# A layernorm whose offset becomes a bias behind W1: two passes straight from PSUM in place of three, and every engine's order laid out again

## The chip, the cores and the metric

The kernel runs on one core of a Trainium2 chip. A core has five engines with a queue each, which run in order and wait for each other by semaphores: TensorE (PE, matrix products into PSUM), VectorE (DVE), ScalarE (ACT), GpSimd (POOL) and SyncE (SP, which here issues every DMA). SBUF is the on-chip memory that all of them work in; PSUM has eight banks of 128 partitions by 512 float32, which PE writes and DVE and ACT read. The metric is the device time of one execution in microseconds (us), taken over several runs.

## The reference

The input is 8 sequences of 256 tokens with 128 features, float32. The program is a macaron: half of a feed-forward block, a state-space block, half of the feed-forward block again, each behind a layernorm.

```python
x = x + 0.5 * ffn(layernorm(x))          # 2 layers
x = x + ssm(layernorm(x))
x = x + 0.5 * ffn(layernorm(x))          # the same 2 layers again

# one layer of ffn
h = shift_token(x)                       # half of the features come from the token before
q, k, v = split(h @ wqkv)                # 8 heads of 64
q, k = rotary(l2norm(q) * qs, l2norm(k) * ks)
x = x + local_attention(q, k, v) @ wo    # windows of 64, each sees itself and the one before
h = shift_token(x)
h = (h - mean) / sqrt(var + 1e-5) * lg + lb
a, g = split(h @ w1 + b1)                # 341 each
x = x + (a * gelu(g)) @ w2 + b2
```

The scale `lg`, the offset `lb` and the bias `b1` are all different from their trivial values. `ssm` has two further norms, a scan over the tokens and a gated feed-forward part.

## The kernel before, in words

Features lie on the partitions and tokens along the free axis. A unit is 512 tokens (two sequences), so there are 4 units; each goes through 4 layers of `ffn` (two before the state-space block, two after), which makes 16 items, numbered g. Unit u of the state-space block runs between items of the two halves.

Each engine's program is a loop over 23 steps. A step calls small functions, each with the number of the item that it works on; one step holds parts of up to three items, for instance the projections of one, the scores of the one before and the feed-forward part of the one before that. The order of the calls inside a step is written out by hand in every engine's own `step`, and with it the tables `B_...` that say which PSUM bank each product uses. Where two products share a bank, PE waits for the semaphore of whoever reads the first of them; those waits stand ahead of the calls in PE's `step`.

What one item does, with the functions that the change and the prediction speak of:

- PE `project` (8 of them, c = 0 to 7: q for 0 to 3, k for 4 to 7) and `values_in` multiply by weights split into a high and a low float32r part, three matmuls per product (L250 to L252). ACT `square`, DVE `cosine` and `swap` read each projection; POOL `sine` and `rotate` (L1545, L1562 for q, L1559 for k) finish the rotary embedding. POOL does two thirds of it in SBUF.
- PE `scores` (4 tiles), DVE `masked_max` (L1256), ACT `exps` (L1010), DVE `invert_sums`, POOL `scale_probs` (L1570), PE `turn_probs` (8 transposes of 4 heads, L461), copies by ACT and DVE, PE `values_out` (L477).
- PE `out_project` (L490), DVE `add_attention_shifted` (L1276, L1277), PE `ln_center` (L497), ACT `ln_square`, PE `ln_var`, ACT `ln_log` and `ln_exp` (which leave 1/std in `r_std`), DVE `normalize` (L1293: `hn` = centred x root, from PSUM to SBUF), DVE `affine` (L1309, two passes over `hn`: `ha`, and the same rounded to float32r in `ha_hi`), POOL `affine_low` (L1577: `ha_lo` = `ha` - `ha_hi`).
- PE `gate` and `up` (3 products each, with W1 split by POOL), ACT `gelu`, DVE `gate`, PE `down`, DVE `add_ffn`.

SP's `step` loads the shifted input H of an item, moves values between partitions, and reloads `w_qk`, `w_v` and `w_1` at each change of layer. The parameters of the feed-forward part (`w_o`, `w_2`, `par`, counted by `ffn_w_loaded`) are loaded once, by `load_rest` (L278), which SP calls after the first input's two transfers.

Of the kernel before, what the change touches and what calls it, by code (L numbers as in the profile page):

```python
# [65 lines left out]
def build(nc, d):  # L66
    with ExitStack() as ctx:
# [14 lines left out]
        B_IN_TURN = 3  # L82
        B_IN_CENT = 2
        B_IN_VAR = 0
        B_P = (0, 3, 6, 0, 1, 6, 3, 7)
        B_KSUM = 6
        B_SPREAD = (7, 3, 4, 0)
        B_QSUM = 3
        B_QTURN = 3
        B_V = (3, 4, 5, 4)  # L90
        B_SCORE = ((7, 5), (0, 6), (7, 1), (7, 1))
        B_T = ((4, 4), (4, 6), (7, 5), (3, 4))
        B_PV = (0, 4, 1, 3)
        B_WO = 5
        B_CENT = 2
        B_VAR = 1
        B_G = (5, 2, 1)
        B_U = (0, 4, 0)
        B_W2 = 2
        B_S_CENT = 2  # L100
        B_S_VAR = 3
        B_S_YMS = 4
        B_S_BU = 7
        B_S_Y = 7
        B_S_XMS = 2
        B_S_GATE = (2, 5, 0)
        B_S_VAL = (0, 1, 3)
        B_S_DOWN = 1
        B_S_CENT2 = 6
        B_S_VAR2 = 2  # L110
        B_FIN = 6
# [65 lines left out]
        hn = sb("hn", [D, UNIT])  # L177
# [36 lines left out]
        f_cent, f_sq, f_var, f_ln, f_rstd, f_hn, ha_high, ha_split = sems("cent sq var ln rstd hn high split", "f_")  # L214
# [41 lines left out]
        def _(sp):  # L256
# [84 lines left out]
            def step(k):  # L341
                if 1 < k < ITEMS + 1 and (k - 1) % UNITS == 0:
                    load_qk((k - 1) // UNITS)
                if 1 < k < ITEMS + 1 and (k - 1) % UNITS == 0:
                    load_v((k - 1) // UNITS)
                load_values(k - 3)
                if 1 < k < ITEMS + 1 and (k - 1) % UNITS == 0:
                    load_1((k - 1) // UNITS)
                load_input(k - 1)
                store(k - 19)  # L350
# [7 lines left out]
        def _(pe):  # L358
# [225 lines left out]
            def step(k):  # L584
                if of_unit(k - 11):
                    if item(k - 6):
                        pe.wait_ge(gelu_done, 3 * (k - 6) + 1)
                ssm_gate(k - 11, 1)
# [3 lines left out]
                ssm_value(k - 11, 2)  # L592
                if item(k - 6):
                    pe.wait_ge(gelu_done, 3 * (k - 6) + 2)
                if of_unit(k - 11):
                    pe.wait_ge(S["silu"], 3 * (k - 11) + 1)
                down(k - 6, 0)
# [3 lines left out]
                ssm_gate(k - 11, 2)  # L601
                if of_unit(k - 11):
                    if of_unit(k - 11):
                        pe.wait_ge(S["gated"], 3 * (k - 11) + 2)
                ssm_down(k - 11, 0)
                if item(k - 6):
                    pe.wait_ge(gelu_done, 3 * (k - 6) + 1)
                if item(k - 5):
                    pe.wait_ge(shift_ready, 4 * (k - 5) + 1)
                if of_unit(k - 11):  # L610
                    pe.wait_ge(S["silu"], 3 * (k - 11) + 2)
                turn_probs(k - 5, 2, 1)
                ssm_down(k - 11, 1)
                if of_unit(k - 1):
                    if item(k - 4):
                        pe.wait_ge(swap_done, 8 * (k - 4) + 7)
                    if of_unit(k - 2):
                        pe.wait_ge(in_copied, k - 1)
                in_turn(k - 1)
                if item(k - 6):  # L620
                    pe.wait_ge(gated_done, 3 * (k - 6) + 1)
                if of_unit(k - 11):
                    pe.wait_ge(S["silu"], 3 * (k - 11) + 3)
                up(k - 6, 2)
                ssm_down(k - 11, 2)
                down(k - 6, 1)
                if item(k - 6):
                    pe.wait_ge(o_copied, 4 * (k - 6) + 4)
                if item(k - 4):
                    pe.wait_ge(swap_done, 8 * (k - 4) + 7)  # L630
                if of_unit(k - 11):
                    pe.wait_ge(S["gated"], 3 * (k - 11) + 3)
                turn_probs(k - 5, 3, 0)
                down(k - 6, 2)
                if of_unit(k - 11):
                    if item(k - 4):
                        pe.wait_ge(k_ln, k - 3)
# [5 lines left out]
                if item(k - 5):  # L643
                    pe.wait_ge(low_copied, 4 * (k - 5) + 4)
                if item(k - 4):
                    pe.wait_ge(swap_done, 8 * (k - 4) + 8)
                if item(k - 4):
                    pe.wait_ge(v_copied, 4 * (k - 4) + 2)
                if of_unit(k - 1):
                    pe.wait_ge(in_copied, k)  # L650
                if of_unit(k - 2):
                    pe.wait_ge(in_ln, k - 1)
# [5 lines left out]
                if item(k - 6):  # L658
                    pe.wait_ge(gelu_done, 3 * (k - 6) + 3)
                if item(k - 4):  # L660
                    pe.wait_ge(swap_done, 8 * (k - 4) + 5)
# [5 lines left out]
                values_in(k - 4, 2)  # L667
                if of_unit(k - 1):
                    if of_unit(k - 2):
                        pe.wait_ge(in_ready, k - 1)  # L670
                    if of_unit(k - 2):
# [1066 lines left out]
```

## Time and profile before

| | |
|---|---|
| runs | 743.28, 743.60, 741.56 us; median 743.28 |
| profiled execution | 741.11 us; span of its instructions 739.3 us |
| granted TensorE clock | 0.983 of full speed on average |
| busy | PE 685.9 us (93%), DVE 574.8 (78%), ACT 573.8 (78%), POOL 550.1 (74%) |
| DMA | 14.0% of 16 engines' span in the main queue |

The span is what lies between the first and the last instruction; 1.8 us of the execution lie around it. Busy time counts what the engine computes, without waits and DMA issue. In a row of the trace a fp32 matmul of 512 columns appears as two records, a group of transposes as four; matmuls overlap, so the distance from one row's start to the next one's says more than its duration.

### The profile page before, as it was taken

The page shows a single profiled execution, that of the slowest core. Times are in us where ns is not written, and L with a number is a line of the kernel's source. Part 1 is how long each engine was busy: PE and PEld are TensorE (multiplying, and loading weights), DVE is VectorE, ACT ScalarE, POOL GpSimd, SP SyncE. Part 2 cuts the span into 40 slices and gives each one's busy share as a digit, 9 for nine tenths or more (in the row PEclk, how much of TensorE's full clock was granted, in tenths as well). Part 3 has the DMA queues.
Part 4 walks back from the last instruction along what each step waited for, and adds up shares of the span by engine and source line. Part 5 has one row for each costly group of instructions (what it writes and reads, how often), then busy time and mean ns, then how long its engine had stood idle before and what let it go on. Part 6 is the DMA issues. An engine that isn't in the chain of part 4 may idle for free.

```text
span 739.3 us, 19295 instructions
## 1 busy us (share of the span) xinstructions
PE 685.9 (93%) x6408; PEld 434.1 (59%) x6408; DVE 574.8 (78%) x1913; ACT 573.8 (78%) x1634; POOL 550.1 (74%) x464
## 2 busy tenths in 40 slices
PE   4668899999999999999999999999999999999875
PEld 2336566666666666655655556566666666666533
DVE  3457697979797978969879789788888979797633
ACT  3448596969697888979969969969696969696942
POOL 3869797899879795867837757739997989787400
PEclk9979899999999999999999999999999999999998
DMA  7220120202020302002011020050202011010101
GB/s 205 76 44 17 23 80 8 72 1 59 1 59 1 102 1 65 1 15 45 1 23 37 1 59 2 1 134 3 58 2 46 14 31 31 15 31 1 45 0 58
DMA packets 16049, 27.13 MB, mean 37 GB/s; under 512 B 2312, under 2 KB 9936, under 8 KB 14928
## 3 DMA queue, kind: packets, MB, share of 16 engines
q1 hardware_dynamic: 15952, 25.90, 14.0%
q8 instruction: 53, 0.87, 0.5%
q14 instruction: 44, 0.36, 0.2%
HBM read 8.08 MB, written 1.05 MB: 12 GB/s over the span
## 4 chain that ended last, share of the span: by engine, by line
PE 49%; POOL 23%; issue 16%; DVE 6%; ACT 4%; DMA 0%; SPq 0%; POOLq 0%; DVEq 0%; ACTq 0%
POOL q_sb L1562 6%; POOL pr L1570 6%; PE psum L250 6%; POOL t_sin L1545 5%; PE psum L252 4%; PE psum L251 4%; PE psum L477 4%; PE psum L529 4%; PE psum L451 4%; PE psum L461 4%; PE psum L536 3%; DVE sc L1256 3%; PE psum L490 3%; ACT pr L1010 3%; POOL k_sb L1559 3%
## 5 line engine op out<-in xcount | busy, mean ns | idle before, releaser
L1010 ACT ACTIVATE pr<-sc,shift 128x128 f32<-128x128 f32 x512 | 198.0, 392 | 1.2 <-DVE shift L1256 1.1
L1545 POOL TENSOR_TENSOR t_sin<-t_swap,rope_l 128x512 f32<-128x512 f32 x128 | 162.0, 1285 | 21.7 <-DVE t_swap L1219 21.7
L1570 POOL TENSOR_TENSOR pr<-pr,r_sum 128x512 f32<-128x512 f32 x128 | 132.7, 1043 | 51.5 <-DVE r_sum L1267 51.1
L1256 DVE CUSTOM_DVE_ANT_0 sc<-psum,mask,neg_rq 128x128 f32<-128x128 f32 x512 | 143.7, 346 | 13.6 <-PE psum L451 13.4
L1211 DVE TENSOR_TENSOR t_cos<-psum,rope_l 128x512 f32<-128x512 f32 x128 | 87.0, 680 | 20.8 <-POOL k_sb L1559 9.0
L1010 ACT ACTIVATION_READ_ACCUMULATOR pr<-sc,shift 128x1 f32 x512 | 97.9, 191 | 0.0
L461 PEld LDWEIGHTS psum<-ident,pr 128*128 128x128 f32 x512 | 62.8, 141 | 56.2 <-issue 43.8
L1028 ACT ACTIVATE oT<-psum 128x512 f32<-128x512 f32 x64 | 37.6, 590 | 73.4 <-PE psum L477 73.4
L1219 DVE STREAM_SHUFFLE t_swap<-psum 128x512 f32<-128x512 f32 x128 | 94.5, 738 | 0.0
L1562 POOL TENSOR_TENSOR q_sb<-t_cos,t_sin 128x512 f32<-128x512 f32 x64 | 86.5, 1373 | 0.0
L461 PE MATMUL psum<-ident,pr 128*128 128x128 f32 x512 | 77.9, 275 | 7.7 <-POOL pr L1570 5.5
L1559 POOL TENSOR_TENSOR k_sb<-t_cos,t_sin 128x512 f32<-128x512 f32 x64 | 80.6, 1284 | 0.0
L958 ACT ACTIVATE sq<-psum 128x512 f32<-128x512 f32 x128 | 74.4, 595 | 7.2 <-PE psum L252 6.9
L1528 POOL TENSOR_TENSOR H_hi<-H,zero 128x512 fp32r<-128x512 f32 x16 | 16.9, 1054 | 70.0 <-PE psum L252 46.4
L451 PE MATMUL psum<-k_sb,q_sb 64*64 64x128 f32 x2048 | 67.2, 274 | 0.7 <-DVE shift L1256 0.7
L1320 DVE SCALAR_TENSOR_TENSOR gated<-psum,par,act_g 128x512 f32<-128x512 f32 (+1 forms) x48 | 35.8, 746 | 40.0 <-ACT act_g L1065 29.9
L477 PE MATMUL psum<-prT,v_a 128*64 128x64 f32 x1024 | 65.5, 228 | 0.4 <-issue 0.2
L451 PEld LDWEIGHTS psum<-k_sb,q_sb 64*64 64x64 f32 x2048 | 55.4, 133 | 15.4 <-issue 14.2
L477 PEld LDWEIGHTS psum<-prT,v_a 128*64 128x64 f32 x1024 | 52.5, 139 | 19.5 <-issue 19.2
L250 PE MATMUL psum<-H_hi,w_qk_lo 128*128 128x512 f32 x128 | 61.9, 484 | 2.1 <-DVE t_swap L1219 2.1
L477 PE MATMUL psum<-prT,v_b 128*64 128x64 f32 x1024 | 63.1, 223 | 0.0
L916 ACT ACT_TABLE_LOAD x47 | 60.3, 1283 | 0.8
(129 smaller groups left out, 1526.5 us busy)
## 6 DMA issues: line engine op xcount, KB each, us to landing
v_a<-v_b SPq DMA_DIRECT2D x16, 512.0 KB, 4.5
v_a<-v_b SPq DMA_DIRECT2D x16, 256.0 KB, 5.2
w_qk<-in_w_qk SPq DMA_DIRECT2D x4, 512.0 KB, 4.3
H<-XS SPq DMA_DIRECT2D x16, 128.0 KB, 3.9
H<-XS SPq DMA_DIRECT2D x16, 127.5 KB, 3.6
w<-in_w SPq DMA_DIRECT2D x4, 341.0 KB, 6.2
X<-in_x SPq DMA_DIRECT2D x4, 256.0 KB, 4.9
w_v<-in_w_v SPq DMA_DIRECT2D x4, 256.0 KB, 4.4
```

Source lines behind the costliest of these rows:

```text
L250: nc.tensor.matmul(out, a_lo, b_hi, start=True, stop=False)
L451: mm = nc.tensor.matmul(bank(B_SCORE[m][h])[64 * w:64 * w + 64, p * 128:(p + 1) * 128], q_sb[rows, p, m * TILE + w * WIN:m * TILE + (w + 1 ...
L461: mm = nc.tensor.transpose(bank(B_T[m][half])[:, i * 128:(i + 1) * 128], pr[:, m % 2, half * HALF + i, :], ident[:])
L477: mm = nc.tensor.matmul(bank(B_PV[m])[64 * h:64 * h + 64, p * TILE + w * WIN:p * TILE + (w + 1) * WIN], v[:, m, 2 * p + h, :], prT[:, m % ...
L1010: e = nc.scalar.activation(pr[:, m % 2, i, :], sc[:, m % 2, i, :], ACT.Exp, bias=shift[:, m % 2, i:i + 1], scale=-1.0, accum_out=p_sum[:, ...
L1211: nc.vector.tensor_tensor(seq_view(t_cos[:, c % 2, :]), seq_view(bank(B_P[c])), rope_l[:, layer_of(g), t:t + 1, :].to_broadcast([128, USEQ ...
L1219: nc.vector.stream_shuffle(t_swap[:, c % 2, :], bank(B_P[c]), SWAP).then_inc(swap_done, 1)
L1256: op = nc.vector.tensor_tensor_reduce(sc[:, m % 2, i, :], psum[:, B_SCORE[m][h], p * 128:(p + 1) * 128], mask[:, m % 2, :], neg_rq[:, m, p ...
L1545: nc.gpsimd.tensor_tensor(seq_view(t_sin[:, c % 2, :]), seq_view(t_swap[:, c % 2, :]), rope_l[:, layer_of(g), t:t + 1, :].to_broadcast([12 ...
L1559: nc.gpsimd.tensor_tensor(k_sb[:, p, :, 1:, :].rearrange("p s w t -> p s (w t)"), seq_view(t_cos[:, c % 2, :]), seq_view(t_sin[:, c % 2, : ...
L1562: nc.gpsimd.tensor_tensor(q_sb[:, p, :], t_cos[:, c % 2, :], t_sin[:, c % 2, :], ALU.add).then_inc(rotated, 1)
L1570: nc.gpsimd.tensor_tensor(p, p, r_sum[:, m % 2, heads].unsqueeze(2).to_broadcast([128, HALF, 128]), ALU.mult)\
```

## The change

The norm's output feeds only W1, so W1 applied to the offset `lb` is a constant vector per layer. The new kernel forms it once per layer on PE (`bias_product`: six products with one column, for items 0 and 4), DVE adds it to `b1` (`add_bias`), and `gelu` and DVE's `gate` take the sum from the new tile `bias` where they took `b1` from `par`. `affine` then has only a scale left: it writes `ha` and `ha_hi` each as centred x `lg` x `r_std`, reading the centred values from PSUM; `normalize`, the tile `hn` and its semaphore go. W1's raw tile is reloaded for the next layer only after `bias_product` has read it. All banks and the order in every engine's `step` are new.

```diff
-        B_CENT = 2
-        B_VAR = 1
+        B_CENT = 1
+        B_VAR = 5
+        B_BIAS = 3
-        hn = sb("hn", [D, UNIT])
+        bias = sb("bias", [128, LAYERS, 2 * NC3])
...
             def load_1(n):
                 if n:
                     sp.wait_ge(w_1_split, n)
+                    sp.wait_ge(bias_summed, min(n, LAYERS))
...
+            def bias_product(g):
+                if g not in (0, UNITS):
+                    return
+                if g == 0:
+                    pe.wait_ge(ffn_w_loaded, 48 * LAYERS)
+                pe.wait_ge(w_1_loaded, 16 * (g // UNITS) + 16)
+                for half in range(2):
+                    for c in range(NC3):
+                        h0, n = HC[c]
+                        at = half * HID + h0
+                        mm = nc.tensor.matmul(bank(B_BIAS)[0:n, half * NC3 + c:half * NC3 + c + 1], w_1[:, at:at + n],
+                                              par[:, layer_of(g), P_LB:P_LB + 1], start=True, stop=True)
+                mm.then_inc(bias_summed, 1)
...
-            def normalize(g):
-                if not item(g):
-                    return
-                dve.wait_ge(f_rstd, g + 1)
-                if g:
-                    dve.wait_ge(ha_high, g)
-                nc.vector.tensor_tensor(hn[:], bank(B_CENT), r_std[:], ALU.mult).then_inc(f_hn, 1)
             def affine(g):
...
-                dve.wait_ge(f_hn, g + 1)
+                dve.wait_ge(f_rstd, g + 1)
...
                 for t in (ha, ha_hi):
-                    op = nc.vector.tensor_scalar(t[:], hn[:], par[:, layer, P_LG:P_LG + 1], par[:, layer, P_LB:P_LB + 1], ALU.mult, ALU.add)
+                    op = nc.vector.scalar_tensor_tensor(t[:], bank(B_CENT), par[:, layer_of(g), P_LG:P_LG + 1], r_std[:], ALU.mult, ALU.mult)
                 op.then_inc(ha_high, 1)
...
+            def add_bias(g):
+                if g not in (0, UNITS):
+                    return
+                dve.wait_ge(bias_summed, layer_of(g) + 1)
+                for rows, cols in ((128, slice(0, 2)), (HC[2][1], slice(2, 3))):
+                    views = [t.rearrange("p (a c) -> p a c", a=2)[0:rows, :, cols]
+                             for t in (bias[:, layer_of(g), :], bank(B_BIAS)[:, 0:2 * NC3], par[:, layer_of(g), P_B1A:P_B1A + 2 * NC3])]
+                    op = nc.vector.tensor_tensor(*views, ALU.add)
+                op.then_inc(bias_ready, 1)
...
 +                bias_product(k - 3)
...
+                if item(k - 5):
+                    pe.wait_ge(f_sq, k - 4)
+                if item(k - 5):
+                    pe.wait_ge(ha_high, k - 4)
...
+                project(k - 3, 6)
```

Three places show what the new order moves. The first is the start of PE's program; L365 turns a unit of the input, L372 centres it, L378 takes its variance, L250 to L252 are the first projection of item 0. Before:

```order
L365 MATMUL psum<-ident,X 128x128 x4
L372 MATMUL psum<-X,center_w 128x512
L378 MATMUL psum<-s_sq,mean_w 128x512
L365 MATMUL psum<-ident,X 128x128 x4
L372 MATMUL psum<-X,center_w 128x512
L250 MATMUL psum<-H_hi,w_qk_lo 128x512
L251 MATMUL psum<-H_lo,w_qk_hi 128x512
L252 MATMUL psum<-H_hi,w_qk_hi 128x512
```

Now, with the bias products of the first layer (L518):

```order
L380 MATMUL psum<-s_sq,mean_w 128x512
L518 MATMUL psum<-par,w 128x1 x2
L518 MATMUL psum<-par,w 85x1
L518 MATMUL psum<-par,w 128x1 x2
L518 MATMUL psum<-par,w 85x1
L251 MATMUL psum<-H_hi,w_qk_lo 128x512
L252 MATMUL psum<-H_lo,w_qk_hi 128x512
L253 MATMUL psum<-H_hi,w_qk_hi 128x512
```

Six products of one column, and the wait for the feed-forward parameters that they carry, now stand ahead of the first projection.

The second place is POOL in an item without state-space work: t_sin is `sine`, q_sb and k_sb are `rotate`, pr is `scale_probs`, ha_lo is `affine_low`. Before:

```order
L1545 TENSOR_TENSOR t_sin<-t_swap,rope_l 128x512 x2
L1562 TENSOR_TENSOR q_sb<-t_cos,t_sin 128x512 x2
L1570 TENSOR_TENSOR pr<-pr,r_sum 128x512
L1545 TENSOR_TENSOR t_sin<-t_swap,rope_l 128x512 x2
L1562 TENSOR_TENSOR q_sb<-t_cos,t_sin 128x512 x2
L1577 TENSOR_TENSOR ha_lo<-ha,ha_hi 128x512
```

Now:

```order
L1590 TENSOR_TENSOR t_sin<-t_swap,rope_l 128x512 x2
L1607 TENSOR_TENSOR q_sb<-t_cos,t_sin 128x512 x2
L1615 TENSOR_TENSOR pr<-pr,r_sum 128x512 x2
L1590 TENSOR_TENSOR t_sin<-t_swap,rope_l 128x512 x2
L1607 TENSOR_TENSOR q_sb<-t_cos,t_sin 128x512
L1622 TENSOR_TENSOR ha_lo<-ha,ha_hi 128x512
L1607 TENSOR_TENSOR q_sb<-t_cos,t_sin 128x512
```

`affine_low` moved ahead of the fourth `rotate`; a second `scale_probs` moved in ahead of it.

The third place is PE behind `out_project` in the same kind of item: L461 (L463 now) turns probabilities, L451 (L453) is the fourth tile of scores, L497 (L499) is `ln_center`, L250 to L252 (L251 to L253) are projections of the next item. Before:

```order
L490 MATMUL psum<-oT,w_o 128x512 x4
L461 MATMUL psum<-ident,pr 128x128 x4
L250 MATMUL psum<-H_hi,w_qk_lo 128x512
L251 MATMUL psum<-H_lo,w_qk_hi 128x512
L252 MATMUL psum<-H_hi,w_qk_hi 128x512
L250 MATMUL psum<-H_hi,w_qk_lo 128x512
L251 MATMUL psum<-H_lo,w_qk_hi 128x512
L252 MATMUL psum<-H_hi,w_qk_hi 128x512
L451 MATMUL psum<-k_sb,q_sb 64x128 x16
L250 MATMUL psum<-H_hi,w_qk_lo 128x512
L251 MATMUL psum<-H_lo,w_qk_hi 128x512
L252 MATMUL psum<-H_hi,w_qk_hi 128x512
```

Now:

```order
L492 MATMUL psum<-oT,w_o 128x512 x4
L463 MATMUL psum<-ident,pr 128x128 x4
L453 MATMUL psum<-k_sb,q_sb 64x128 x16
L463 MATMUL psum<-ident,pr 128x128 x4
L499 MATMUL psum<-H,center_w 128x512
L251 MATMUL psum<-H_hi,w_qk_lo 128x512
L252 MATMUL psum<-H_lo,w_qk_hi 128x512
L253 MATMUL psum<-H_hi,w_qk_hi 128x512
```

Projections 0 and 1 moved ahead of `out_project` and 2 and 3 behind `ln_center` (before, `ln_center` follows the last row shown by one more projection). What follows up to projection 6 differs in one point: one of the two `values_out` there moved on into the next step.

## Rows read from the trace of the kernel before

**Rows 1.** Windows: length, then busy us (x count) of PE, PEld, DVE, ACT, POOL
```profile
119.94:274.04 154.10, 150.17 (x1553) 98.96 (x1553) 130.51 (x460) 126.21 (x384) 137.00 (x115) 1.00 0.15 36
274.04:482.51 208.47, 208.07 (x1703) 123.78 (x1702) 174.01 (x512) 179.27 (x457) 142.80 (x118) 1.00 0.10 22
482.51:675.48 192.97, 188.39 (x1943) 123.99 (x1943) 164.06 (x577) 159.53 (x483) 165.52 (x138) 1.00 0.14 35
675.48:739.30 63.82, 48.30 (x463) 30.54 (x462) 31.66 (x106) 33.04 (x95) 14.31 (x14) 0.96 0.11 30
```

**Rows 2.** PE's waits by releaser: us in total, times, longest us
```profile
PE psum L250 <- POOL ha_lo L1577: 6.6, 10, 0.9
```

**Rows 3.** PE's timeline in one attention step: start us, us, instruction
```profile
572.78 0.60 PE L461 MATMUL psum<-ident,pr 128*128 128x128 f32 x4
...
574.70 1.10 PE L451 MATMUL psum<-k_sb,q_sb 64*64 64x128 f32 x32
577.35 1.02 PE L497 MATMUL psum<-H,center_w 128*128 128x512 f32 x2
...
583.25 0.34 PE L477 MATMUL psum<-prT,v_a 128*64 128x64 f32 x4
...
585.26 0.50 PE L250 MATMUL psum<-H_hi,w_qk_lo 128*128 128x512 f32 x1
...
586.06 0.60 PE L461 MATMUL psum<-ident,pr 128*128 128x128 f32 x4
586.41 0.48 PE L250 MATMUL psum<-H_hi,w_qk_lo 128*128 128x512 f32 x1
...
589.40 0.47 PE L250 MATMUL psum<-ha_hi,w_lo 128*128 128x512 f32 x1 [0.66 <-POOL ha_lo L1577]
```

**Rows 4.** POOL's timeline in the same step
```profile
581.51 1.05 POOL L1570 TENSOR_TENSOR pr<-pr,r_sum 128x512 f32<-128x512 f32 x1
...
584.98 2.93 POOL L1562 TENSOR_TENSOR q_sb<-t_cos,t_sin 128x512 f32<-128x512 f32 x2
587.87 1.28 POOL L1577 TENSOR_TENSOR ha_lo<-ha,ha_hi 128x512 fp32r<-128x512 f32 x1
```

**Rows 5.** DVE's timeline in the same step
```profile
583.96 0.68 DVE L1293 TENSOR_TENSOR hn<-psum,r_std 128x512 f32<-128x512 f32 x1
584.68 0.63 DVE L1309 TENSOR_SCALAR ha<-hn,par 128x512 f32<-128x512 f32 x1
585.24 1.51 DVE L1309 TENSOR_SCALAR ha_hi<-hn,par 128x512 fp32r<-128x512 f32 x1
```

**Rows 6.** Lines L1309, L1562 and L1329: duration ns min/median/max, first and last start
```profile
L1309 DVE TENSOR_SCALAR ha<-hn,par x16: 545/624/804, 106.4 to 721.6; 128x512 f32<-128x512 f32 x16
L1309 DVE TENSOR_SCALAR ha_hi<-hn,par x16: 535/1506/1515, 106.9 to 722.1; 128x512 fp32r<-128x512 f32 x16
...
L1562 POOL TENSOR_TENSOR q_sb<-t_cos,t_sin x64: 1259/1290/1751, 26.5 to 663.4; 128x512 f32<-128x512 f32 x64
...
L1329 DVE SCALAR_TENSOR_TENSOR XS<-psum,par,XS x16: 750/751/752, 120.0 to 732.9; 128x512 f32<-128x512 f32 x16
```

**Rows 7.** The first 50 us: timeline, and the DMA issues of par to landing
```profile
18.32 0.43 SPq L282 DMA_DIRECT2D par<-in_par  x1
...
20.48 0.80 PE L250 MATMUL psum<-H_hi,w_qk_lo 128*128 128x512 f32 x1
...
par<-in_par SPq DMA_DIRECT2D x2, 4.5 KB, 3.3
...
42.31 2.50 POOL L1559 TENSOR_TENSOR k_sb<-t_cos,t_sin 128x512 f32<-128x512 f32 x2
44.13 2.48 DVE L1235 TENSOR_TENSOR k_sb<-k_sb,psum 128x512 f32<-128x512 f32 x4 [2.54 <-PE psum L406]
...
48.03 1.10 PE L451 MATMUL psum<-k_sb,q_sb 64*64 64x128 f32 x32
```

**Rows 8.** Weight loads of a fp32 product, two to a matmul: ns min/median/max
```profile
L490 PEld LDWEIGHTS psum<-oT,w_o x128: 186/190/190, 90.8 to 713.9; 128*128 128x128 f32 x128
```

More of the change, by code:

```diff
@@ L699, in step @@
                 if item(k - 4):
-                    pe.wait_ge(k_ready, 4 * (k - 4) + 4)
+                    pe.wait_ge(k_ready, 4 * (k - 4) + 2)
+                scores(k - 4, 0)
+                if of_unit(k - 10):
+                    if item(k - 4):
+                        pe.wait_ge(v_copied, 4 * (k - 4) + 2)
+                ssm_product(k - 10, "var", "sq", B_S_VAR, mean_w, s_sq[:])
+                if item(k - 5):
+                    pe.wait_ge(o_copied, 4 * (k - 5) + 3)
+                if of_unit(k - 2):
+                    pe.wait_ge(in_ready, k - 1)
+                if of_unit(k - 2):
+                    pe.wait_ge(in_sq, k - 1)
+                values_in(k - 4, 2)
+                if item(k - 4):
+                    pe.wait_ge(k_ready, 4 * (k - 4) + 4)
+                values_in(k - 4, 3)
+                if item(k - 6):
+                    pe.wait_ge(gated_done, 3 * (k - 6) + 3)
+                if item(k - 4):
+                    pe.wait_ge(v_copied, 4 * (k - 4) + 2)
+                if of_unit(k - 10):
+                    pe.wait_ge(S["ln"], k - 9)
+                turn_probs(k - 5, 3, 0)
+                if item(k - 4):
+                    pe.wait_ge(k_ready, 4 * (k - 4) + 3)
+                if item(k - 5):
+                    pe.wait_ge(shift_ready, 4 * (k - 5) + 4)
+                turn_probs(k - 5, 3, 1)
+                if k - 3 in (0, UNITS):
+                    if item(k - 5):
+                        pe.wait_ge(o_copied, 4 * (k - 5) + 2)
+                bias_product(k - 3)
+                if item(k - 4):
+                    pe.wait_ge(rq_ready, k - 3)
+                if item(k - 4):
+                    pe.wait_ge(v_copied, 4 * (k - 4) + 3)
                 if of_unit(k - 11):
@@ L813, in step @@
-                if item(k - 4):
-                    pe.wait_ge(low_copied, 4 * (k - 4) + 2)
-                values_out(k - 4, 1)
+                    pe.wait_ge(swap_done, 8 * (k - 3) + 5)
+                gate(k - 5, 2)
+                if item(k - 4):
+                    pe.wait_ge(o_copied, 4 * (k - 4) + 1)
+                if item(k - 5):
+                    pe.wait_ge(o_copied, 4 * (k - 5) + 2)
+                if of_unit(k - 10):
+                    pe.wait_ge(S["xln"], k - 9)
+                up(k - 5, 0)
@@ L1579, in step @@
             def step(k):
-                scale_probs(k - 7, 3, 0)
+                rotate(k - 6, 3)
+                sine(k - 6, 4)
+                rotate(k - 6, 4)
+                sine(k - 6, 5)
+                rotate(k - 6, 5)
+                scale_probs(k - 7, 2, 1)
                 sine(k - 6, 6)
@@ L1607, in step @@
                 rotate(k - 5, 1)
+                scale_probs(k - 6, 1, 1)
                 scale_probs(k - 6, 2, 0)
```

624 lines of the change are left out of this document (298 added, 326 removed).

## The prediction

> **What bounds the kernel now.** I read the busy times by stretches first, cut where `spread_k` starts in a step, then the waits of the busiest engine, then one step's timeline on PE, POOL and DVE. The reader is to see in the stretches that PE bounds the middle [rows 1]: in the four steps with state-space work it is busy 208.07 of 208.47 us, so nothing can be won there unless PE's own work shrinks. In the nine steps with attention alone (four from 119.94 us, five from 482.51) it idles 3.93 and 4.58 us, together 8.5, nearly one per step. The list of PE's waits says for what: 6.6 us in ten waits for `ha_lo` [rows 2], the low half of the norm's output. The timelines show one of them. PE's row at 589.40 carries a wait of 0.66 us [rows 3]. POOL had begun `ha_lo` only at 587.87, right behind a pair of `rotate` that took 2.93 us [rows 4], while DVE wrote `ha` and `ha_hi` [rows 5]. A q `rotate` takes 1.26 us at best and 1.75 at worst, and `ha_hi` 0.535 alone but 1.506 in the median [rows 6]: the two engines hold each other up there, POOL by 0.49 us and DVE by 0.97. So in an attention step a POOL chain ends last, at `ha_lo`.
>
> **The change part by part.** *DVE.* Removed per item: 0.68 + 0.63 + 1.51 = 2.82 us [rows 5]. Added: two passes from PSUM. The nearest row is `add_ffn`, the same operation with one PSUM and one SBUF tensor and a column of `par`: 0.751 us in all sixteen, from 0.750 to 0.752 [rows 6], so it is never held up. Two make 1.50, a gain of 1.3 us per item on an engine that is not the bound. The median `ha` and `ha_hi` are slow only because POOL runs: alone they took 0.545 and 0.535, and there the gain is 0.68 + 1.08 - 1.50 = 0.26 us. That is the last item's case.
>
> The Trainium skill, "VectorE: DVE Perf Modes", section "Why PSUM operands drop a tier", speaks against the new form: an operand in PSUM keeps a float32 operation at the base rate, while a `tensor_scalar` within SBUF can do twice that. The trace agrees (0.535 against 0.751), and by that rule alone an item would gain 0.26 instead of 1.3 us; the rows of POOL's stretched `rotate` say that the fast form is not to be had while POOL works.
>
> *POOL.* If the new passes leave POOL alone, `rotate` loses its 0.49 us. Besides, `affine_low` moves ahead of one `rotate` (-1.26) and behind one more `scale_probs`, which before stood behind it (+1.05 [rows 4]). By these `ha_lo` is 0.7 us earlier within POOL's own queue, as much as the wait of 0.66. What is late next: the fourth `rotate` and all behind it up to the scores of the next step, by 1.28 us of `ha_lo`, less the 0.49.
>
> *PE in the attention steps.* Of the 8.5 us idle, nine waits for `ha_lo` at some 0.63 us are 5.7. I take 6.5, since the order was moved around the other waits too. Bounds: 0 (each wait comes back elsewhere) and 8.5 (all idle time goes). Steps in which POOL also splits weights are its fullest and gain least; this is why I stay well short of 8.5.
>
> *PE's start.* `bias_product` stands ahead of the first projection and waits for all feed-forward parameters; the last of them is issued at 18.32 and lands 3.3 us later, at 21.6 [rows 7]. The six products are twelve records of one column. No row shows such a thing: from below, four turns in 0.35 us (586.06 to 586.41, [rows 3]) give 0.09 each, 1.1 us; from above, twelve weight loads of 0.19 [rows 8] with no overlap, 2.3. I take 1.1, since turns also load new weights for each short product. The first projection goes from 20.48 to 22.7: +2.2. The rotary chain on POOL moves with it; its cover is behind its end. The last pair of `rotate` ends at 44.81 and the k scaling on DVE at 46.61, but the first scores start at 48.03 [rows 7], because PE first centres an input and turns q's roots; the new order does both earlier, which can give back 1.4. Net +0.8, bounds -1 and +4 (no cover, and the input's own norm later, as unit 1 is now turned ahead of unit 0's variance).
>
> *The second layer's bias* sits in a step where PE is nearly full: +1.1, bounds 0 and 2.3. DVE's two tiny additions per layer and the changed bias tile cost nothing on the path: DVE idles at the start, and `gelu` follows steps later. SP's extra wait before reloading W1 is for products done long before the split that SP awaits anyway; if not, the next input, queued behind it, would be late, and the first layer's W1 would show it.
>
> *The four state-space steps*: 0, bounds -0.4 (their idle time) and +2 (a new stall). *The end*: the last item saves 0.26; but softmax work of the last item now stands behind the `gelu` of the item before it, and PE idles 15.5 us in that stretch [rows 1], so it can move by 3 either way. I take -0.3.
>
> Sum: -6.5 + 0.8 + 1.1 + 0 - 0.3 = -4.9 on the profiled execution's 741.11 (739.3 of span and 1.8 around it): 736.2. The median of the runs, 743.28, lies 2.2 above that execution, and by it the sum gives 738.4. I forecast 737.5, between the two. The bounds together are -13 and +11.
>
> **The rivals.** *The wait comes back elsewhere* (20%). POOL's work per item hardly shrinks, and the scores wait for the last `rotate`, which `ha_lo` now precedes by more work. For it: POOL is busy 165.52 of 192.97 us in the last attention steps, and 0.66 us is little in a chain across five engines. Against it: 27 us of POOL slack there. The time is 741.1 to 743, start and bias paid and nothing gained: within what can be told.
>
> *Projection 6 waits for the affine* (15%), the slow side. The centred values' bank is now needed by projection 6, and it is free only after the second new pass; before, it was free after `hn`. From the end of `out_project` (572.78) to projection 6 (586.41) PE has 13.6 us [rows 3]. The new order takes out two projections (0.8 each by 585.26 to 586.06), a `values_out` (1.0, half of 583.25 to 585.26) and gains or loses nothing else large but one turn (0.35): 10.7 are left. The norm's chain reached `hn` 11.2 us after 572.78 [rows 5]; `ln_center` stood 4.6 behind it and will stand 1.8 behind (two turns and a score tile of 1.1), so the passes should begin 8.4 and end 9.9 us after it: 0.8 of slack. If DVE is late because `cosine` and `swap` precede the sum on DVE, each us beyond the slack costs nine. It decides from about 2 us late: 1.2 of wait against 0.63 won is +5, with the start and bias 1.9 more: 748.
>
> *POOL is still held up* (10%): the new passes also read `r_std` in SBUF. Then only the order moves `ha_lo`, by 0.2 us, and of the 6.5 perhaps 3 come: 740 to 741.5. Against it stands `add_ffn`'s steady 0.751.
>
> The Trainium skill, "SBUF — State Buffer", section "Who interferes with whom", gives the port that DVE and GpSimd share to a DVE operation in a two-port mode or with two SBUF inputs. The new passes have one SBUF tensor and one in PSUM, so by it POOL gets its 0.49 us back; no row here shows this very operation beside `rotate`.
>
> **How the numbers follow.** The forecast has 55%, the rivals 20, 15 and 10. About 0.3% (2.2 us) is what a measurement of this kernel can tell from no change, so faster means below 741.1 and slower above 745.5. Of the forecast 51 fall under faster and 4 under same; of the first rival 4, 14 and 2; of the second 15 under slower; of the third 7, 2 and 1. Faster 62%, same 20%, slower 18%. The likeliest case's own range is 733 to 741; the range for all is 731 to 745, which leaves the second rival's worst and a start twice as dear outside.
>
> **What would show it.** Right: in the new profile PE's waits for `ha_lo` are gone or under 2 us in total, the two passes take 0.75 each, no q `rotate` takes over 1.35 us, the nine attention steps are about 0.7 us shorter each, the state-space steps keep 52.1, the first projection starts near 22.7 and the bias products take 1.1 to 2.3 us per layer. Wrong: a wait of projection 6 for `ha_high`, of the scores for a k `rotate`, or of the first projection for H behind the weight splits, once per step; or a start later by over 4 us.

## The result: 730.8 us, a gain twice the predicted one

| | before | predicted | after |
|---|---|---|---|
| median of the runs, us | 743.44 (741.56 to 744.80, 4 runs) | 737.5 (731 to 745) | 730.79 (730.21 to 731.40, 4 runs) |
| profiled execution, us | 741.11 | 736.2 | 731.40 |

The ratio is 0.9825, with an interval of 0.981 to 0.9841: clearly faster, as forecast, but by 12.65 us where 5.9 were expected, and 0.2 us below the range.

The windows of the changed kernel, cut where `spread_k` starts in a step as in [rows 1] and with its columns:

```profile
0.00:121.09 121.09, 89.36 (x727) 55.83 (x728) 73.15 (x260) 73.76 (x207) 89.46 (x81) 0.92 0.26 71
121.09:269.49 148.40, 148.12 (x1565) 100.44 (x1565) 124.77 (x458) 126.61 (x385) 135.82 (x115) 1.00 0.15 38
269.49:476.90 207.41, 204.98 (x1704) 125.00 (x1703) 163.38 (x508) 170.73 (x455) 144.07 (x118) 1.00 0.11 26
476.90:663.63 186.73, 184.94 (x1943) 124.16 (x1943) 157.39 (x571) 158.96 (x478) 163.48 (x138) 1.00 0.13 30
663.63:729.60 65.97, 49.46 (x498) 31.89 (x497) 31.46 (x104) 35.74 (x104) 16.24 (x15) 0.96 0.11 29
```

Set against the same cuts of before, in us:

| stretch | before | after | difference | predicted |
|---|---|---|---|---|
| start, to the spread of item 2 | 119.94 | 121.09 | +1.15 | +0.8 |
| nine attention steps | 347.07 | 335.13 | -11.94 | -6.5 + 1.1 |
| four state-space steps | 208.47 | 207.41 | -1.06 | 0 |
| the end | 63.82 | 65.97 | +2.15 | -0.3 |
| span | 739.30 | 729.60 | -9.70 | -4.9 |

So the attention steps hold the surprise. One of them in windows, before:

```profile
560.02:598.46 38.44, 37.46 (x390) 24.75 (x389) 32.60 (x115) 31.51 (x96) 31.94 (x28) 1.00 0.12 29
```

and the same step after:

```profile
552.57:589.25 36.68, 36.68 (x389) 24.79 (x389) 31.18 (x114) 31.62 (x97) 31.88 (x28) 1.00 0.13 30
```

The reader is to see two things. PE's idle time went from 0.98 us to nothing. And its *busy* time fell as well, from 37.46 to 36.68, with the same products (the count differs by one record) at the same granted clock. Part of that fall is waiting too, as the rows of the two steps show further down.

What had been waited for is gone. In the list of PE's waits, the row of [rows 2] now reads:

```profile
PE psum L251 <- POOL ha_lo L1622: 0.3, 1, 0.3
```

The new passes and the q `rotate` (duration in ns, min/median/max):

```profile
L1342 DVE SCALAR_TENSOR_TENSOR ha<-psum,par,r_std x16: 723/740/752, 106.8 to 711.6; 128x512 f32<-128x512 f32 x16
L1342 DVE SCALAR_TENSOR_TENSOR ha_hi<-psum,par,r_std x16: 729/742/751, 107.4 to 712.3; 128x512 fp32r<-128x512 f32 x16
...
L1607 POOL TENSOR_TENSOR q_sb<-t_cos,t_sin x64: 1270/1294/1326, 32.4 to 652.9; 128x512 f32<-128x512 f32 x64
```

Both passes take 0.74 us, and no q `rotate` takes more than 1.326 where [rows 6] had 1.751. That maximum was not the old passes' doing, though: the four q `rotate` above 1.7 us stood in the state-space steps beside `ssm_add`, DVE's addition of two SBUF tensors (`XS` and `s_d`). Beside the old passes of an attention step a `rotate` took 1.47 to 1.49, some 0.2 more than elsewhere, and that is gone. `ssm_add` still holds POOL up: in the four state-space steps `ha_lo` now stands beside it and takes 1.73 to 1.75 us, against 1.31 in the median.

### The profile page after: what moved, and what is told of

Its sections match the earlier page's. It is cut to its first block and busy times, and to the rows that moved or that the text cites. A ratio compares the mean times of both kernels' runs of the same rounds, so it can differ in the third digit from the quotient of the medians.

```text
span 729.6 us, 19336 instructions
## 1 busy us (share of the span) xinstructions
PE 676.8 (93%) x6432; PEld 437.3 (60%) x6432; DVE 550.1 (75%) x1901; ACT 565.8 (78%) x1626; POOL 549.1 (75%) x464
## 3 DMA queue, kind: packets, MB, share of 16 engines
HBM read 8.08 MB, written 1.05 MB: 13 GB/s over the span
## 5 line engine op out<-in xcount | busy, mean ns | idle before, releaser
L1604 POOL TENSOR_TENSOR k_sb<-t_cos,t_sin 128x512 f32<-128x512 f32 x64 | 82.6, 1301 | 2.5
L995 ACT ACTIVATE sq<-psum 128x512 f32<-128x512 f32 x128 | 72.4, 591 | 13.6 <-PE psum L253 11.2
L1607 POOL TENSOR_TENSOR q_sb<-t_cos,t_sin 128x512 f32<-128x512 f32 x64 | 81.9, 1293 | 0.9 <-PE psum L453 0.9
L463 PEld LDWEIGHTS psum<-ident,pr 128*128 128x128 f32 x512 | 59.6, 140 | 31.2 <-issue 26.1
L463 PE MATMUL psum<-ident,pr 128*128 128x128 f32 x512 | 76.1, 276 | 2.0 <-POOL pr L1615 1.3
L453 PE MATMUL psum<-k_sb,q_sb 64*64 64x128 f32 x2048 | 67.8, 276 | 3.0 <-DVE t_swap L1258 1.5
L453 PEld LDWEIGHTS psum<-k_sb,q_sb 64*64 64x64 f32 x2048 | 56.2, 134 | 16.2 <-issue 15.7
L251 PE MATMUL psum<-H_hi,w_qk_lo 128*128 128x512 f32 x128 | 62.1, 485 | 2.5 <-POOL H_lo L1579 1.5
L1037 ACT ACTIVATE v_b<-psum 128x512 f32<-128x512 f32 x64 | 38.0, 594 | 29.7 <-PE psum L253 29.5
L492 PE MATMUL psum<-oT,w_o 128*128 128x512 f32 x128 | 57.7, 593 | 1.7 <-ACT oT L1065 1.7
L1266 DVE COPY prT<-psum 128x512 f32<-128x512 f32 x64 | 43.4, 679 | 12.7 <-PE psum L463 11.9
```

The source lines that it names most:

```text
L453: mm = nc.tensor.matmul(bank(B_SCORE[m][h])[64 * w:64 * w + 64, p * 128:(p + 1) * 128], q_sb[rows, p, m * TILE + w * WIN:m * TILE + (w + 1 ...
L463: mm = nc.tensor.transpose(bank(B_T[m][half])[:, i * 128:(i + 1) * 128], pr[:, m % 2, half * HALF + i, :], ident[:])
L995: nc.scalar.activation(sq[:, c % PAIRS, :], bank(B_P[c]), ACT.Square).then_inc(squared, 1)
L1604: nc.gpsimd.tensor_tensor(k_sb[:, p, :, 1:, :].rearrange("p s w t -> p s (w t)"), seq_view(t_cos[:, c % 2, :]), seq_view(t_sin[:, c % 2, : ...
L1607: nc.gpsimd.tensor_tensor(q_sb[:, p, :], t_cos[:, c % 2, :], t_sin[:, c % 2, :], ALU.add).then_inc(rotated, 1)
```

## The experiments

Steps and stretches below are cut as above. First the two halves of the change by themselves, the order without the new passes and the passes without the new order.

**New order, old passes.**

```diff
+                nc.vector.tensor_tensor(hn[:], bank(B_CENT), r_std[:], ALU.mult).then_inc(f_hn, 1)
+                dve.wait_ge(f_hn, g + 1)
                 for t in (ha, ha_hi):
-                    op = nc.vector.scalar_tensor_tensor(t[:], bank(B_CENT), par[:, layer_of(g), P_LG:P_LG + 1], r_std[:], ALU.mult, ALU.mult)
+                    op = nc.vector.tensor_scalar(t[:], hn[:], par[:, layer_of(g), P_LG:P_LG + 1], par[:, layer_of(g), P_LB:P_LB + 1], ALU.mult, ALU.add)
```

> The changed kernel with its new order, banks and bias products, but with the norm's old three passes on VectorE (hn from PSUM, then ha and ha_hi from hn with scale and offset; gelu and gate take b1 as before, so the bias sum is formed and not read). Theory A (the new order is what was won; the form of the passes costs nothing that is on the path): in the changed kernel's row of one attention step POOL starts ha_lo 1.5 us behind ha_hi's end and projection 6 starts 1.8 us behind it, so 1.3 us more on VectorE is hidden; only POOL's rotate gets its 0.49 us back as a delay, of which 0.46 lies hidden ahead of gate 0. 730.5 to 733.5 us, attention steps 36.7 to 37.0, PE's waits for ha_lo under 2 us in total. Theory B (the two passes from PSUM are what was won, since they leave POOL alone): rotate beside the old passes takes 1.75 again, ha_lo is waited for 0.5 us or more in ten items: 736 or more.

Measured: 749.43 us (746.95 to 751.08), 0.76% slower than before (ratio 1.0076, 1.0058 to 1.0094). Theory A fell by 16 us. B's number holds, and so does its sign of ten waits for `ha_lo` (6.5 us); its `rotate` of 1.75 does not (1.48 to 1.50 beside the passes, and 1.72 again only beside `ssm_add`). But most of the loss lies where neither theory had looked. The window of the state-space steps:

```profile
271.55:491.04 219.49, 209.78 (x1703) 128.16 (x1702) 170.19 (x512) 170.65 (x455) 144.58 (x118) 0.98 0.10 25
```

The four state-space steps take 219.49, 12.1 more than in the changed kernel and 11.0 more than before. The wait that does it, from PE's list:

```profile
PE psum L554 <- ACT s_sq L1116: 7.8, 4, 2.0
```

VectorE's timeline ahead of one such wait (start us, us, instruction):

```profile
354.89 0.66 DVE L1338 TENSOR_TENSOR hn<-psum,r_std 128x512 f32<-128x512 f32 x1
355.58 1.05 DVE L1347 TENSOR_SCALAR ha<-hn,par 128x512 f32<-128x512 f32 x1
356.55 1.52 DVE L1347 TENSOR_SCALAR ha_hi<-hn,par 128x512 fp32r<-128x512 f32 x1
358.00 0.73 DVE L1423 SCALAR_TENSOR_TENSOR s_d<-s_u,s_par,psum 128x512 f32<-128x512 f32 x1
```

The norm holds VectorE for 3.1 us, and the state-space unit's own chain (`s_d`, then XS, squared by ACT for PE's L554) stands right behind it. The same place in the changed kernel:

```profile
349.38 0.73 DVE L1342 SCALAR_TENSOR_TENSOR ha<-psum,par,r_std 128x512 f32<-128x512 f32 x1
350.04 0.73 DVE L1342 SCALAR_TENSOR_TENSOR ha_hi<-psum,par,r_std 128x512 fp32r<-128x512 f32 x1
350.69 0.73 DVE L1418 SCALAR_TENSOR_TENSOR s_d<-s_u,s_par,psum 128x512 f32<-128x512 f32 x1
```

1.3 us instead of 3.1, which is nearly the whole wait of 1.8 to 2.0. In this place the short passes let the chain start in time, and the long ones do not.

**Old order, new passes** (the offset is left out of the computation).

```diff
-                nc.vector.tensor_tensor(hn[:], bank(B_CENT), r_std[:], ALU.mult).then_inc(f_hn, 1)
...
-                    op = nc.vector.tensor_scalar(t[:], hn[:], par[:, layer, P_LG:P_LG + 1], par[:, layer, P_LB:P_LB + 1], ALU.mult, ALU.add)
+                    op = nc.vector.scalar_tensor_tensor(t[:], bank(B_CENT), par[:, layer, P_LG:P_LG + 1], r_std[:], ALU.mult, ALU.mult)
```

> The kernel before in its old order and banks, with only the two passes centred x scale x root from PSUM in place of the three; the offset is left out of the computation and no bias is formed. Theory B (the form is what was won): rotate at 1.26 to 1.30 throughout, ha_lo 0.49 us earlier, the wait of 0.66 falls to about 0.2 in ten items: 743.4 - 4.5 = about 739, attention steps 37.9 to 38.0. Theory A (the order): under 2 us are gained, 741.5 to 743.5, attention steps 38.2 or more, since PE's 37.5 us of busy time in a step and its other waits stay.

Measured: 741.63 us (738.20 to 742.96, 12 runs; ratio 0.9969, 0.9954 to 0.9985), 2.2 us gained. That time is Theory A's (741.5 to 743.5) and not Theory B's 739, but the steps are nearer to B's. Its windows:

```profile
121.93:274.38 152.45, 150.07 (x1554) 98.97 (x1553) 125.77 (x457) 126.11 (x384) 135.54 (x115) 1.00 0.15 37
274.38:484.75 210.37, 208.16 (x1703) 123.72 (x1703) 172.12 (x508) 180.14 (x457) 142.88 (x118) 1.00 0.09 22
484.75:675.92 191.17, 188.62 (x1943) 124.02 (x1943) 157.85 (x571) 159.63 (x483) 163.70 (x138) 1.00 0.15 35
```

The nine attention steps gain 3.45, or 0.38 each (a typical one takes 38.05), where Theory B had 37.9 to 38.0. But the state-space steps lose 1.9, by a wait of PE for the bank of the centred values, four times 0.5:

```profile
PE psum L536 <- DVE ha_hi L1305: 1.9, 4, 0.5
```

That is the mechanism of the prediction's second rival, the bank that is held longer, at another place than it named. In the changed kernel, with its own table of banks, no such wait stands in these steps.

This run also tells what held POOL up, since its order is the old one. `ssm_add` and the pair of `rotate` beside it in a state-space step, then the pair beside the new passes in an attention step:

```profile
302.76 1.64 DVE L1375 TENSOR_TENSOR XS<-XS,s_d 128x512 f32<-128x512 f32 x1
302.57 2.97 POOL L1557 TENSOR_TENSOR q_sb<-t_cos,t_sin 128x512 f32<-128x512 f32 x2
586.53 2.54 POOL L1557 TENSOR_TENSOR q_sb<-t_cos,t_sin 128x512 f32<-128x512 f32 x2
```

The first pair takes 2.97 us with the new passes as it took 2.98 with the old ones. The second takes 2.54 where [rows 4] had 2.93: these 0.39 us are the gain of the step.

**`affine_low` back behind the fourth `rotate`**, in the changed kernel.

```diff
                 rotate(k - 6, 3)
+                affine_low(k - 8)
...
                 rotate(k - 5, 2)
-                affine_low(k - 7)
```

(In the last step it keeps its place, for the last item.)

> The changed kernel with affine_low (POOL) put back behind the fourth q rotate, as it stood before; nothing else moves. If POOL's order is a term of the gain: ha_lo ends 1.28 us later, 0.46 of it hidden ahead of gate 0, so every attention step and perhaps the others wait 0.8 us again: nine to ten waits, 738 to 739 us. If the place of affine_low was not what ended the wait (the freed rotate was): under 1 us of change, 730.5 to 731.8.

Measured: 742.72 us (740.05 to 744.13, 12 runs). PE waits for `ha_lo` again:

```profile
PE psum L251 <- POOL ha_lo L1622: 10.7, 9, 1.5
```

Nine waits, 10.7 us, and the profile's span is 10.5 longer than the changed kernel's: 1.2 us per wait where 0.8 were expected, and 742.72 us where 738 to 739 were. So this one place in POOL's queue carries as much as the whole difference between the two kernels' profiles; the short `rotate` alone does not pay for it.

**The old passes again, but behind the state-space chain.**

```diff
-                affine(k - 6)
                 ssm_skip(k - 11)
                 ssm_add(k - 11)
+                affine(k - 6)
```

> The new order with the old three passes, as in the run of 749.4 us, but with VectorE's affine moved behind ssm_skip and ssm_add (in attention steps nothing stands between, so nothing moves there). Theory E (the old passes cost the four state-space steps 3.0 us each, because their 3.1 us, 354.89 to 358.00, stand ahead of the y chain that PE awaits: a wait of 1.8 to 2.0 for s_sq, and behind it a granted clock of 0.97 in three of the four): the wait for s_sq falls under 0.5, a wait of about 0.7 for ha_lo takes its place at the gate, the clock is 1.00, state-space steps of 52.5 to 53, 739 to 743 us. Rival F (the passes hold up POOL and VectorE wherever they stand): state-space steps stay at 54 or more, 746 or more.

Measured: 739.01 us (737.81 to 739.16), 10.4 less than with the passes ahead of the chain. The wait for `s_sq` is not among PE's waits in the state-space steps any more, and these are back:

```profile
272.59:480.92 208.33, 205.23 (x1704) 124.91 (x1703) 165.84 (x512) 170.33 (x455) 143.75 (x118) 1.00 0.11 26
```

Theory E is confirmed, and three of the four steps are below its 52.5 to 53 us (the second takes 53.15): the wait for `ha_lo` that it expected in exchange did not come in these steps. Of the 11.2 us won there 7.8 are the wait; most of the rest is the clock, which was 0.97 in three of the four steps behind that wait and is 1.00 now.

**Two more runs of high-low products per step**, in the changed kernel.

```diff
-                values_out(k - 5, 3)
                 project(k - 3, 0)
+                values_out(k - 5, 3)
...
+                project(k - 3, 4)
                 values_out(k - 4, 0)
...
-                project(k - 3, 4)
```

> The changed kernel with two calls of PE exchanged in every step: projection 4 ahead of values_out 0 and projection 0 ahead of values_out 3. The same products, two more runs of high-low products per step (seven instead of five; eight in the kernel before). Theory K (part of the 0.8 us that PE's busy time fell per step is fewer changes between kinds of product: the first product of a run takes 0.34 us to the next one's start, the others 0.23): 0.2 to 0.3 us more in each attention step (36.67 becomes about 36.9), 733 to 735 us in all. Rival (a change of kind costs nothing, the busy time fell because of waits that the records hide): steps of 36.67 and 730.5 to 731.5.

Measured: 747.82 us (746.24 to 749.74), 17 us more, where Theory K had 2 to 4 and its rival nothing. 6.4 us of it lie in the state-space steps, which neither had considered. One attention step:

```profile
564.27:601.84 37.57, 37.37 (x389) 24.65 (x389) 31.34 (x114) 31.60 (x98) 31.69 (x28) 1.00 0.13 30
```

The step is 0.89 longer and its busy time 0.69. From one row's start to the next, the step's 54 products of this kind take 13.94 us in seven runs and 13.63 in five: 0.15 per run, as K says. But that is only 0.3 of 0.89. Another 0.4 stands ahead of two products that waited, `ln_center` (0.3) and projection 0 (0.1), and only half of that shows as idle. So the experiment shows that PE's busy time depends on the order of the calls; it does not by itself divide the 0.78 between changes of kind and hidden waits. The rows of the steps before and after do, further down.

**The start: the bias products one step later**, ahead of `spread_k` of item 0.

```diff
-                bias_product(k - 3)
+                if k - 3:
+                    bias_product(k - 3)
...
+                if k - 4 == 0:
+                    bias_product(0)
                 spread_k(k - 4)
```

> The changed kernel with the first layer's bias products moved from ahead of the first projection to the next step, ahead of spread_k of item 0, where PE waited 2.47 us anyway; VectorE's addition moves with it. Theory C (the start's delay of 5.5 us, first spread at 47.44 against 41.91, is paid in full and the two shorter steps behind it, 1.5 and 2.8 us, are the new order's steady gain): the first projection starts at 22.3 instead of 26.0 and the whole program ends 3 to 4 us earlier, 726.8 to 727.8. Theory D (most of the delay is given back behind it, because POOL's chain at the start has slack): 729.6 to 731.

Measured: 730.38 us (729.99 to 732.58), no difference to the changed kernel. The first projection did start at 22.94 instead of 26.02, but the products had landed behind the wait that they were to fill, and took 1.8 us on the path. Theory D's number came for a reason that was neither theory's, so the next run moved them into another wait.

**The start again**: the products go behind `q_turn`, and the variance of input unit 0 goes ahead of the turning of unit 1.

```diff
                 q_turn(k - 4)
+                if k - 4 == 0:
+                    bias_product(0)
...
+                if k == 1:
+                    in_variance(0)
                 in_turn(k)
```

> The changed kernel with two moves at the start of PE's program: the first layer's bias products go behind q_turn of item 0 (PE then waits 2.5 us for the rotary chain anyway), and the variance of input unit 0 goes ahead of the turning of unit 1, as it stood before the change (the changed kernel waits 2.2 us there for the second input's transfer). Theory C (the start is a chain without slack and is paid in full): first projection at 21 against 26.0, first spread near 42.6 against 47.4, the end 4 to 5 us earlier: 726 to 727. Theory D (the two steps behind give it back): 729.5 to 731.

Measured: 728.62 us (727.43 to 729.22; ratio to before 0.9799, 0.9774 to 0.9823). The profile has

```profile
40.88 1.25 PE L518 MATMUL psum<-par,w 128*128 128x1 f32 x12
43.54 1.14 PE L408 MATMUL psum<-rk_rows,head_row 32*128 32x512 f32 x8 [1.41 <-DVE t_swap L1264]
```

and a span of 725.6, 4.0 less than the changed kernel's first profile, with the first spread 3.9 us earlier: by the profiles the start was paid in full, as Theory C had it. By the medians 2.2 of it remain, which lies between the two theories; the runs do not overlap (727.43 to 729.22 against 730.21 to 731.40), and this is the fastest version.

**Both kernels once more**, for a second profile each.

> The kernel before, unchanged, for a second profile. The prediction's sum stood on an execution of 741.11 us, the low end of what the kernel before shows in all runs (741.07 to 745.39, median 743.8). If the start's clock makes the difference (in the profile of the old order with the new passes the first centring of unit 1 took 2.04 us instead of 1.10 and the first spread came at 44.55 instead of 41.91): a first spread at 43.5 to 45, the stretches behind it as in the first profile within 0.5 us, 743 to 745 in all. If not: a first spread near 41.9 and the difference spread over the attention steps.

> The changed kernel, unchanged, for a second profile: 730 to 731.5 us. If only the start varies: the four stretches behind the spread of item 2 (148.40, 207.41, 186.73, 65.97 us in the first profile) return within 0.5 us each.

Measured: 745.24 and 732.64 us, 0.2 and 1.1 above what was expected, one execution each (and before, the first spread came at 45.68 where 43.5 to 45 were expected). The kernel before:

```profile
0.00:122.42 122.42, 92.56 (x751) 56.63 (x751) 75.08 (x259) 75.75 (x215) 90.42 (x82) 0.94 0.25 67
122.42:276.52 154.10, 150.03 (x1554) 98.93 (x1553) 130.59 (x460) 126.19 (x384) 137.01 (x115) 1.00 0.15 36
276.52:485.05 208.53, 208.12 (x1704) 123.74 (x1703) 174.64 (x512) 179.25 (x457) 142.89 (x118) 1.00 0.10 22
485.05:677.98 192.93, 188.42 (x1943) 123.97 (x1943) 164.07 (x576) 159.56 (x483) 165.42 (x138) 1.00 0.14 35
677.98:743.50 65.52, 49.91 (x463) 31.55 (x462) 31.67 (x106) 33.05 (x95) 14.34 (x14) 0.91 0.11 29
```

The three middle stretches return to within 0.06 us of [rows 1]. All of the 4.2 us between the two executions lies in the start (2.5) and the end (1.7). In the end the granted clock is 0.91 against 0.96. In the start the centring of unit 1 shows it:

```profile
15.01 2.05 PE L372 MATMUL psum<-X,center_w 128*128 128x512 f32 x2 [1.93 <-ACT X L923]
```

In the first profile the same product took 1.10 at 14.66. (The clock column of the start's row, 0.94, does not tell this: over the first 25 us, with products of 2.05 us, it reads 1.00.) The changed kernel returns within 0.3 us in all four later stretches and 1.1 later at the spread of item 2.

By this second pair the stretches differ by -0.25 (start), -11.89 (attention steps), -1.27 (state-space steps) and +0.71 (the end), -12.70 in all. So the middle of the program gives the same answer in both pairs, while the sizes for the start and the end, +1.15 and +2.15 above, hold for the first pair alone.

## Why the prediction was wrong, point by point

**The attention steps, -6.5 with a lower bound of -8.5: the step that failed.** Measured -11.94. The prediction took PE's idle time, 8.5 us in nine steps, as the most that could be won. That is the error: it held PE's busy time fixed. The rows of one step show 0.98 of idle time and 0.78 of busy time gone. PE's rows overlap (a product lasts 0.40 us and the next one starts 0.23 behind it), so a wait shows as idle only from the end of the row before, and its first part counts as busy. Two waits of the step before, from PE's timeline:

```profile
562.99 0.60 PE L423 MATMUL psum<-ident,rq_rows 128*128 128x128 f32 x4
563.77 0.63 PE L461 MATMUL psum<-ident,pr 128*128 128x128 f32 x4 [0.19 <-DVE k_sb L1235]
...
588.35 0.40 PE L252 MATMUL psum<-H_hi,w_qk_hi 128*128 128x512 f32 x1
589.40 0.47 PE L250 MATMUL psum<-ha_hi,w_lo 128*128 128x512 f32 x1 [0.66 <-POOL ha_lo L1577]
```

and the same places after:

```profile
579.53 0.39 PE L253 MATMUL psum<-H_hi,w_qk_hi 128*128 128x512 f32 x1
579.80 0.47 PE L251 MATMUL psum<-ha_hi,w_lo 128*128 128x512 f32 x1
...
586.12 0.60 PE L425 MATMUL psum<-ident,rq_rows 128*128 128x128 f32 x4
586.56 0.60 PE L463 MATMUL psum<-ident,pr 128*128 128x128 f32 x4
```

Taken from start to start, in us:

| place in the step | before | after | difference | shown as idle before |
|---|---|---|---|---|
| last projection to gate (the wait for `ha_lo`) | 1.05 | 0.27 | -0.78 | 0.66 |
| `q_turn` to the next turning | 0.78 | 0.44 | -0.34 | 0.19 |
| `q_sum` (578.74, after 573.68) to the next product | 1.22 | 1.02 | -0.20 | 0.13 |
| all other places | | | -0.44 | 0 |
| the step | 38.44 | 36.68 | -1.76 | 0.98 |

So three waits were worth 1.32 us per step where the idle time shows 0.98; the 0.34 between them is part of the fall in busy time. The other 0.44 is spread over the step, and the rows do not say how much of it comes from fewer changes between kinds of product; three runs fewer at the 0.15 above would be 0.45, an estimate. The fall in busy time goes with the order and not with the passes. Old order with new passes:

```profile
198.24:236.29 38.05, 37.48 (x389) 24.74 (x389) 31.34 (x114) 31.51 (x96) 31.53 (x28) 1.00 0.13 30
```

New order with old passes:

```profile
568.14:605.21 37.07, 36.80 (x390) 24.80 (x389) 32.99 (x115) 31.61 (x97) 31.94 (x28) 1.00 0.13 30
```

37.5 in the old order with either passes, 36.7 to 36.8 in the new one. In such a step the passes win 0.39 and the order 1.37, and together they make the 1.76. ("Order" means the order of the calls with its table of banks; no run takes these two apart.) The old step had eight runs of high-low products and the new one has five, which the prediction's own rows of the order showed in part; their price stood in the timeline that [rows 3] is cut from (0.34 to the second product of a run, 0.23 within it), and the prediction put it at nothing.

**The wait for `ha_lo`.** That it would go was right, and by the two means named. Their sizes were not. The prediction took 0.49 us of hold-up from the slowest `rotate` of [rows 6], which stands beside `ssm_add` in a state-space step; the passes held up two `rotate` per step by 0.2 each, and that the sum, 0.39, comes near 0.49 is luck. The wait itself is 0.78 a step from start to start, not the visible 0.66. Of that the passes alone remove 0.37 (0.68 are left in the old order with the new passes, 226.56 to 227.24), and the order the rest. Without `affine_low`'s new place the waits are 10.7 us, so that move is worth more than the 0.7 that the prediction reckoned within POOL's queue.

**The second layer's bias, +1.1.** The products took 1.2 us, near the 1.1 foreseen, but the step that holds them has idle time to give. In the changed kernel this step, and the same step of the second half, which has no bias:

```profile
157.76:195.86 38.10, 37.98 (x402) 26.07 (x401) 31.20 (x116) 31.74 (x97) 37.73 (x32) 1.00 0.13 29
514.64:552.57 37.93, 36.85 (x389) 24.79 (x388) 31.40 (x114) 31.63 (x97) 37.69 (x32) 1.00 0.13 29
```

0.17 us were paid; POOL's splitting of weights leaves PE 1.08 of idle time there anyway.

**The start, +0.8.** The sum came out at +1.15 in the first pair of profiles, by luck: two errors cancel (and -0.25 in the second pair). The first products of one column:

```profile
18.59 1.10 PE L380 MATMUL psum<-s_sq,mean_w 128*128 128x512 f32 x2 [0.34 <-ACT s_sq L968]
23.75 2.41 PE L518 MATMUL psum<-par,w 128*128 128x1 f32 x12 [4.06 <-DMA par<-in_par]
26.02 0.77 PE L251 MATMUL psum<-H_hi,w_qk_lo 128*128 128x512 f32 x1
```

They took 2.41, twice the value chosen and just above the upper bound; the same twelve records took 1.25 in the second layer, so they ran at the lower of TensorE's two levels (granted clock 0.50 from 22 to 31 us), where PE stood after its wait of 4.06. `par` landed at 23.7, not 21.6: it is issued at 20.16 instead of 18.32, behind the transfers of H, and those wait for the input's norm, which comes later because PE now turns unit 1 first and waits 2.2 us for it. The prediction had named that only inside a bound. The first projection came 3.3 us later than predicted and the first spread at 47.44 against 41.91, "a start later by over 4 us", which the prediction had named as a sign against it. The two steps behind it then took 35.63 and 38.02 us against 37.17 and 40.86: they share the faster order, and in the second one the spread ran at the higher level (1.14 us against 2.09). That level is luck too: in the changed kernel's second profile the spread took 2.09 there and the step 39.22. The moved start shows that the delay was real and that 2.2 us of it (by the medians) to 4.0 (by the profiles) could be had back.

**The state-space steps, 0.** Measured -1.06, below the bound of -0.4. PE's busy time fell by 3.1 there too, and 2.4 of idle time stand against it. The prediction was near by its sum, but had no sight of what the passes were worth in them: with the old ones in the same place the new order loses 11 us, and with the old ones behind the chain nothing.

**The end, -0.3 with 3 either way.** Measured +2.15. From `out_project` of the last item to the end it is 27.62 us against 28.03, so the last item's own gain is 0.41 where 0.26 were predicted. The loss lies ahead of it: there PE is busy 1.2 us longer, since 35 more records of products stand in this stretch, and idles 1.3 us more, in part for softmax work that now stands behind the `gelu`. That is read from the rows and was not tried, and in the second pair the whole stretch loses only 0.71.

**The rivals.** None of them came. Projection 6 starts 1.8 us behind the end of `ha_hi` in the step above, where the prediction reckoned 0.8 of slack. The Trainium skill, "SBUF — State Buffer", section "Who interferes with whom", ruled the third one out, and the trace agrees: in the old order, a `rotate` beside the new passes, which have one operand in PSUM, takes at most 1.32 us in the attention steps. The rule of the Trainium skill, "VectorE: DVE Perf Modes", section "Why PSUM operands drop a tier", holds for one pass (0.74 against 0.535 alone), but the sum by it, 0.26 us per item, would have missed that the fast form took 1.05 and 1.52 where POOL worked beside it (new order, old passes).

**The base.** The forecast stood between two bases, one of them a single execution of 741.11 us. That was the low end of 23 runs of before (741.07 to 745.39, median 743.79); against its second profile it was favoured by TensorE's clock in the start and the end alone. The second pair of profiles differs by 12.6 us, as the medians do.

## What to carry to other kernels

Where PE bounds a stretch, its idle time is no ceiling for what a new order can win: take the distances from one row's start to the next, since part of a wait counts as busy, and count how often the kind of product changes. A row's slowest case says nothing of a cause until one has looked at what stood beside it. A change of form and a change of order are not two terms of a sum: here the passes alone won 2.2 us, the order alone lost 5.6, and both together won 12.7, because the order put another chain right behind what the form had made short. One call moved was enough to turn the order's loss into a gain of 4.8. Before a sum is built on one profile, compare that execution with all runs of its kernel and look for a start or an end that ran at another clock.

## What the runs showed of the hardware

The same products cost PE 37.5 us of busy time per step in one order and 36.7 in the other, of which 0.34 is waiting that the rows' overlap hides. A DVE addition of two SBUF tensors stretched a `rotate` of POOL from 1.29 to 1.73 us, and two passes within SBUF stretched it to 1.48; passes from PSUM did not (1.31). A wait in a stretch that is otherwise full cost more than itself: behind three of the four waits for `s_sq`, of 2.01 us each, the granted clock fell to the lower level within about 1 us, and those steps have 0.97; behind the fourth, of 1.79, it did not fall. Such a step took 55.30 us where the one that kept 1.00 took 54.01:

```profile
326.38:380.39 54.01, 51.51 (x427) 31.29 (x426) 42.51 (x129) 42.87 (x113) 37.30 (x30) 1.00 0.09 21
380.39:435.69 55.30, 53.01 (x427) 32.43 (x426) 42.05 (x129) 42.87 (x113) 32.95 (x27) 0.97 0.09 20
```

(Both from the new order with the old passes.) And products of one column are not cheap: twelve records took 1.2 us at the higher level and 2.4 at the lower.
